# Expert row tiles of 256 instead of 128, products in halves of 64 stationary columns, and the whole shared expert ahead of the tiles

**Trace summary.** One profiled execution on the slowest core, in us unless ns is written; L12 is line 12 of the kernel. 1 busy time (PEld: TensorE's weight loads), 2 busy tenths in 40 slices (PEclk: granted clock), 3 DMA queues, 4 the chain that ended last, 5 costly groups with the idle time before them and its releaser, 6 DMA issues.

```text
span 242.1 us, 5698 instructions
## 1 busy us (share of the span) xinstructions
PE 220.7 (91%) x1637; PEld 178.8 (74%) x1637; DVE 165.5 (68%) x574; ACT 133.0 (55%) x335; POOL 115.7 (48%) x188
## 2 busy tenths in 40 slices
PE   5988899999999999999999977999999999999930
PEld 4864566666666657556869857999999999999820
DVE  2686687979987878788766850676657676766154
ACT  2228676767474757756624322666666666666400
POOL 2626415163548584757747730244455544546300
PEclk9999999999999999999999997999999999999995
DMA  5983808172405030121031132222232222211295
GB/s 190 350 275 97 238 1 262 51 238 73 136 22 156 17 99 5 50 73 38 22 122 45 60 113 56 68 69 66 76 86 67 68 70 77 69 45 37 47 326 180
DMA packets 23712, 25.06 MB, mean 104 GB/s; under 512 B 4025, under 2 KB 18186, under 8 KB 23682
## 3 DMA queue, kind: packets, MB, share of 16 engines
q1 hardware_dynamic: 20596, 19.61, 27.4%
q0 software_dynamic: 2272, 4.72, 6.0%
q10 hardware_dynamic: 814, 0.37, 0.5%
HBM read 17.84 MB, written 6.85 MB: 102 GB/s over the span
## 4 chain that ended last, share of the span: by engine, by line
PE 74%; DVE 10%; DMA 6%; ACT 3%; issue 2%; SPq 1%; ACTq 1%; POOL 0%; POOLq 0%; DVEq 0%
PE ps L950 14%; PE ps L962 14%; PE ps L763 10%; PE ps L728 9%; PE ps L746 6%; PE ps L884 4%; DVE mx L1051 3%; PE ps L696 3%; DMA eo<-expert_out_scratch 3%; PE ps L938 2%; DVE mx L1054 2%; ACT probs L561 1%; PE ps L710 1%; DVE pT L1062 1%; DMA rows<-in_L_ffn_sb_dram 1%
## 5 line engine op out<-in xcount | busy, mean ns | idle before, releaser
L536 POOL DMA_INDIRECT expert_out_scratch<-ysw,xg x39 | 37.3, 957 | 47.8 <-DVE ysw L1257 47.5
L465 POOL DMA_INDIRECT sorted_scratch<-yr,sloti x32 | 32.2, 1007 | 23.8 <-DVE sloti L1138 16.4
L1264 DVE TENSOR_SCALAR hT<-ps,bT 128x128 f32<-128x128 f32 x78 | 23.8, 346 | 27.9 <-PE ps L950 27.7
L950 PE MATMUL ps<-tx,w 128*128 128x128 f32 x312 | 41.9, 277 | 0.3 <-DVE xa L1144 0.3
L962 PE MATMUL ps<-W,hT 128*128 x312 | 41.2, 275 | 0.0
L950 PEld LDWEIGHTS ps<-tx,w 128*128 128x128 f32 x312 | 38.6, 194 | 0.4 <-DVE xa L1144 0.4
L962 PEld LDWEIGHTS ps<-W,hT 128*128 128x128 f32 x312 | 38.0, 192 | 0.0
L571 ACT COPY pT<-ps 128x512 f32<-128x512 f32 (+2 forms) x48 | 23.4, 545 | 14.3 <-PE ps L746 14.1
L667 ACT ACTIVATE hT<-ps,bT 128x128 f32<-128x128 f32 x78 | 24.5, 363 | 11.8 <-PE ps L950 11.7
L746 PE MATMUL ps<-ident,probs 128*128 128x128 f32 x208 | 30.3, 279 | 0.3 <-ACT pT L571 0.3
L728 PE MATMUL ps<-cT,q 64*128 64x512 f32 (+2 forms) x128 | 26.9, 526 | 2.2 <-ACT probs L561 2.2
(11 more groups left out here) (183 smaller groups left out, 365.6 us busy)
## 6 DMA issues: line engine op xcount, KB each, us to landing
W<-in_L_ffn_ew_dram SPq DMA_DIRECT2D x16, 256.0 KB, 4.7
craw<-in_ctx_dram SPq DMA_DIRECT2D x8, 384.0 KB
cpv<-in_ctx_dram SPq DMA_DIRECT2D x8, 384.0 KB
xg<-sorted_scratch SPq DMA_DIRECT2D x39, 66.0 KB, 1.9
eo<-expert_out_scratch SPq DMA_DIRECT2D x8, 256.0 KB, 5.0
out_dram<-xa SPq DMA_DIRECT2D x4, 256.0 KB, 2.9
xa<-in_x_dram SPq DMA_DIRECT2D x1, 768.0 KB, 5.7
expert_out_scratch<-ysw,xg POOLq DMA_INDIRECT x39
```

What stands on the lines that cost most here:

```text
L465: gp.indirect_dma_start(xs_d, bass.IndirectOffsetOnAxis(sloti[b % 2][:, s, k:k + 1], 0), yr[b % YB][:, s, k, :], None).then_inc(sorted_in[ ...
L536: gp.indirect_dma_start(eo_d, bass.IndirectOffsetOnAxis(xg[t % XG][:, DST:DST + 1].bitcast(U32), 0), ysw[t % YW][:], None).then_inc(scatte ...
L950: last = mm(ps[:, 1 + 2 * (t % 2) + j // 2, (j % 2) * P:(j % 2 + 1) * P], w1[t % 3][:, j * P:(j + 1) * P], tx[t % 2][:], start=True, stop= ...
L1264: last = v.tensor_scalar(hT[t % 2][:, j, :], ps[:, 2 + 2 * (t % 2), (j - 2) * P:(j - 1) * P], bT[:, j, bass.ds(e[-1], 1)], 0.0, ALU.add, A ...
```

**Timings so far.**

- median of 3 runs: 242.76 us (242.53 to 243.75)
- the profiled execution: 243.8 us, with a span of 242.1 us
- PE (TensorE matmul) busy: 220.7 us, 91%
- DVE (VectorE) busy: 165.5 us, 68%
- ACT (ScalarE) busy: 133.0 us, 55%
- POOL (GpSimd) busy: 115.7 us, 48%
- first tile's transpose starts: 146.88 us
- last tile's product ends, and the step behind it on the chain starts: 223.98 us
- granted TensorE clock: 1.00 of 2.4 GHz in nearly all stretches, 0.91 from 142 to 160 us

**Reference program.**

```python
x = x + attention(layernorm(x), ctx)          # scores 256 x 1601 per batch, float32
h = layernorm(x)
normed = h * rsqrt(mean(h * h) + 1e-8) * norm_weight
shared = relu(normed @ sw1 + sb1) @ sw2 + sb2
probs = sigmoid(normed @ router_w.T)
scores, idx = top_k(probs, 2)
w = scores / (sum(scores) + 1e-6)
for each expert e:                             # ew1[e]: 128 x 512, ew2[e]: 512 x 128
    eo[e] = relu(normed @ ew1[e] + eb1[e]) @ ew2[e] + eb2[e]
out = x + shared + sum over the two experts of w * eo
```

**Patch.** A tile holds 256 sorted rows; there are 4096/256 + 7 = 23 of them. Both products of an expert now have the tile's rows as the moving operand (256 columns) and the weights as the stationary one, each block of 128 stationary columns in two halves of 64 that write different halves of the partitions. The second product so comes out transposed: VectorE adds the bias (now one value per partition) into `yT`, TensorE transposes it back, ScalarE applies the routing weight. Two scatters of 128 rows follow for each tile. VectorE copies all of an expert's weights for a tile (`w12`, 1024 columns) and not only the first matrix (`w1`, 512). The shared expert's second product is turned around in the same way (512 moving columns, bias in `turned_sum`, transposes in `back`), and all 16 of its steps stand ahead of the tiles or between the first three. The attention's queries product is halved too. The blank rows are made and written at a later batch, and there are more of them.

```diff
-    R = T + P
+    TW = 2 * P
+    R = T + TW
     ROW = D + 4
     DST, WT = D, D + 1
     YB = 3
-    SLT = TOPK * T // P + E - 1
+    SLT = TOPK * T // TW + E - 1
     G = 6
     SLG = (SLT + 3 + G - 1) // G
-    XG = 10
+    XG = 8
     YW = 4
-    ZT = E + E
+    ZE = 2 * E
+    ZT = ZE + 2 * (E - 1)
...
-        xg = [sb(f"xg{i}", [P, ROW]) for i in range(XG)]
-        tx = [sb(f"tx{i}", [P, P]) for i in range(2)]
-        w1 = [sb(f"w1{i}", [P, H]) for i in range(3)]
-        hT = [sb(f"hT{i}", [P, HB, P]) for i in range(2)]
-        b2w = [sb(f"b2w{i}", [P, D]) for i in range(3)]
-        ysw = [sb(f"ysw{i}", [P, D]) for i in range(YW)]
-        b2B = sb("b2B", [P, E, D])
+        xg = [sb(f"xg{i}", [P, 2, ROW]) for i in range(XG)]
+        tx = [sb(f"tx{i}", [P, TW]) for i in range(2)]
+        w12 = [sb(f"w12{i}", [P, 2 * H]) for i in range(3)]
+        hT = [sb(f"hT{i}", [P, HB, TW]) for i in range(2)]
+        yT = [sb(f"yT{i}", [P, TW]) for i in range(2)]
+        ysw = [sb(f"ysw{i}", [P, 2, D]) for i in range(YW)]
...
-        LATE = SH - HB
-        SUM_BANK = [4, 5, 4, 7]
+        SUM_BANK = [4, 5, 4, 6]
...
-                if b == 0:
+                if b == 3:
                     sp.wait_ge(zero_out, 1)
-                    nc.sync.dma_start(xs_d[E * R:E * R + E * P, :].rearrange("(j p) d -> p j d", p=P),
-                                      blank[:, E:ZT, :]).then_inc(zero_in, 16)
+                    nc.sync.dma_start(xs_d[E * R:E * R + (E - 1) * TW, :].rearrange("(j p) d -> p j d", p=P),
+                                      blank[:, ZE:ZT, :]).then_inc(zero_in, 16)
...
-                nc.sync.dma_start(xg[i % XG][:], xs_d[bass.ds(r, P), :]).then_inc(xg_in[i % XG], 16)
+                    sp.wait_ge(scattered[(i - XG) % YW], 32 * ((i - XG) // YW + 1))
+                nc.sync.dma_start(xg[i % XG][:], xs_d[bass.ds(r, TW), :].rearrange("(p s) d -> p s d", s=2)).then_inc(xg_in[i % XG], 16)
...
-                pool.wait_ge(ty_out, t + 1)
-                gp.indirect_dma_start(eo_d, bass.IndirectOffsetOnAxis(xg[t % XG][:, DST:DST + 1].bitcast(U32), 0),
-                                      ysw[t % YW][:], None).then_inc(scattered[t % YW], 16)
+                for s in range(2):
+                    pool.wait_ge(ty_out, 2 * t + s + 1)
+                    gp.indirect_dma_start(eo_d, bass.IndirectOffsetOnAxis(xg[t % XG][:, s, DST:DST + 1].bitcast(U32), 0),
+                                          ysw[t % YW][:, s, :], None).then_inc(scattered[t % YW], 16)
...
+            def turned_sum(c):
+
+                act.wait_ge(rest_in, 16 * 7)
+                act.wait_ge(down_done, HB * (c + 1))
+                wait(act, back_full, c)
+                a.activation(shT[:], ps[:, SUM_BANK[c], :], ACT.Identity, bias=sb2c[:]).then_inc(turned_out, 1)
...
-            for n in range(8, LATE):
+            turned_sum(0)
+            for n in range(8, 12):
                 relu_shared(n)
                 fill_tail(n - 8 + E // 2)
+                if n == 10:
+                    turned_sum(1)
+            for n in range(12, SH):
+                relu_shared(n)
+                if n == 14:
+                    turned_sum(2)
...
-                    a.activation(tx[i % 2][:], ps[:, 7 * (i % 2), 0:P], ACT.Copy, scale=cols[:, NW:NW + 1]).then_inc(tx_out, 1)
+                    a.activation(tx[i % 2][:], ps[:, 7 * (i % 2), 0:TW], ACT.Copy, scale=cols[:, NW:NW + 1]).then_inc(tx_out, 1)
                 if there(i - 1):
                     t = i - 1
                     act.wait_ge(tup_full, 2 * t + 1)
                     wait(act, td_full, t - 1)
                     for j in range(2):
-                        last = a.activation(hT[t % 2][:, j, :], ps[:, 1 + 2 * (t % 2), j * P:(j + 1) * P], ACT.Relu,
+                        last = a.activation(hT[t % 2][:, j, :], ps[:, 1 + 2 * (t % 2), j * TW:(j + 1) * TW], ACT.Relu,
                                             bias=bT[:, j, bass.ds(e[-1], 1)])
                     last.then_inc(thA_out, 1)
-                    wait(act, ty_out, t - 2)
-                    a.activation(b2w[t % 3][:], b2B[:, e[-1], :], ACT.Copy, scale=xg[t % XG][:, WT:WT + 1]).then_inc(b2w_out, 1)
-
-            act.wait_ge(bias_in, 16)
-            slot_tiles(act, cycle, e0, 0)
-
-
-            for n in range(LATE, SH):
-                relu_shared(n)
+                if there(i - 3):
+                    t = i - 3
+                    act.wait_ge(ty_full, t + 1)
+                    if t >= YW:
+                        act.wait_ge(scattered[t % YW], 32 * (t // YW))
+                    for s in range(2):
+                        a.activation(ysw[t % YW][:, s, :], ps[:, 6, s * P:(s + 1) * P], ACT.Copy,
+                                     scale=xg[t % XG][:, s, WT:WT + 1]).then_inc(ty_out, 1)
+
+            cycle(0, window(e0, 0))
+            cycle(1, window(e0, 1))
+            turned_sum(NC - 1)
+            slot_tiles(act, cycle, e0, 2)
...
-                mm(MJ, wqk[:, 0:2 * KD], xnT[:], start=True, stop=True).then_inc(q_full, 1)
+                for m in range(0, P, MH):
+                    last = mm(MJ[m:m + MH], wqk[:, m:m + MH], xnT[:], start=True, stop=True)
+                last.then_inc(q_full, 1)
...
-                k = SUM_BANK[c]
-                if j == 0 and c >= 2:
-                    pe.wait_ge(shared_out, c - 1)
+                if j == 0 and c == 2:
+                    pe.wait_ge(shared_out, 1)
+                if j == 0 and c == 3:
+                    pe.wait_ge(lg_out, B)
                 pe.wait_ge(relu_out, n + 1)
-                if j == 0:
-                    mm(ps[:, k, :], ones[1][0:2, :], sb2hl[:].rearrange("p t d -> p (t d)"), start=True, stop=False)
+                for m in range(0, P, MH):
+                    last = mm(ps[m:m + MH, SUM_BANK[c], :], w2s[:, j, m:m + MH], sh[j][:], start=(j == 0), stop=(j == HB - 1))
+                last.then_inc(down_done, 1)
+
+            def back(c):
+
+                pe.wait_ge(turned_out, c + 1)
                 for t in range(CH // P):
-                    last = mm(ps[:, k, t * P:(t + 1) * P], sh[j][:, t * P:(t + 1) * P], w2s[:, j, :],
-                              start=False, stop=(j == HB - 1 and t == CH // P - 1))
-                last.then_inc(down_done, 1)
+                    last = tr(ps[:, SUM_BANK[c], t * P:(t + 1) * P], shT[:, t * P:(t + 1) * P], ident[:])
+                last.then_inc(back_full, 1)
...
             up(8)
-            for n in range(9, LATE):
+            back(0)
+            for n in range(9, 13):
                 down(n - 4)
                 up(n)
-            down(LATE - 4)
-
-            def cycle(i, e):
+            up(13)
+            back(1)
+            for n in range(14, SH):
+                down(n - 5)
+                up(n)
+            down(11)
+            down(12)
+
+            def cycle(i):
                 if there(i):
                     pe.wait_ge(xg_in[i % XG], 16 * (i // XG + 1))
                     wait(pe, tx_out, i - 1)
-                    tr(ps[:, 7 * (i % 2), 0:P], xg[i % XG][:, 0:D], ident[:]).then_inc(tx_full, 1)
+                    for s in range(2):
+                        last = tr(ps[:, 7 * (i % 2), s * P:(s + 1) * P], xg[i % XG][:, s, 0:D], ident[:])
+                    last.then_inc(tx_full, 1)
                 if there(i - 1):
                     t = i - 1
                     pe.wait_ge(tx_out, t + 1)
-                    pe.wait_ge(w1_out, t + 1)
+                    pe.wait_ge(w12_out, t + 1)
                     for j in range(HB):
                         if j == 0:
                             wait(pe, thA_out, t - 1)
@@ -947,39 +982,44 @@
                             wait(pe, thB_out, t - 1)
                             if t == 1:
                                 pe.wait_ge(shared_out, NC - 1)
-                        last = mm(ps[:, 1 + 2 * (t % 2) + j // 2, (j % 2) * P:(j % 2 + 1) * P],
-                                  w1[t % 3][:, j * P:(j + 1) * P], tx[t % 2][:], start=True, stop=True)
+                        for m in range(0, P, MH):
+                            last = mm(ps[m:m + MH, 1 + 2 * (t % 2) + j // 2, (j % 2) * TW:(j % 2 + 1) * TW],
+                                      w12[t % 3][:, j * P + m:j * P + m + MH], tx[t % 2][:], start=True, stop=True)
                         if j % 2 == 1:
                             last.then_inc(tup_full, 1)
+                if there(i - 3):
+                    t = i - 3
+                    pe.wait_ge(yT_ev, t + 1)
+                    wait(pe, ty_out, 2 * t)
+                    if t == 0:
+                        pe.wait_ge(shared_out, NC)
+                    for s in range(2):
+                        last = tr(ps[:, 6, s * P:(s + 1) * P], yT[t % 2][:, s * P:(s + 1) * P], ident[:])
+                    last.then_inc(ty_full, 1)
                 if there(i - 2):
                     t = i - 2
-                    wait(pe, ty_out, t - 1)
+                    wait(pe, yT_ev, t)
```

(151 more changed lines are left out.)

**After the run.** The edit cost 14.5% of the run time.

The kernel after takes 279.21 us (median, 276.36 to 280.68), against 242.90 us for the kernel before on the same chip: a ratio of 1.145, with a 95% interval of 1.136 to 1.154. It is 36 us slower. The forecast was 271 us, in a range that ended at 279, so the median lies at the very edge of the range.

The account below looks back on a forecast made before the run. The prediction took TensorE to bound the kernel where the change acts. It summed 242.8 us + 22 (tiles) + 5 (shared expert) + 2 (end) - 1 (regained in the first tiles' bubbles) = 271 us, range 262 to 279 us.

Parts of the forecast that it names:

- The direction and the main limit: Whole kernel: slower by over 0.5% with chance 0.92; TensorE bounds the tiles, which hold more padding, VectorE and ScalarE behind.
- the price of a tile in halves: Tiles: eight pairs of halves, 3.5 to 3.85 us, plus four transposes, 0.44 us: about 4.15 us, adding 22 us over 23.
- The shared expert's term: Ahead of the tiles: steps 12 to 15, no longer hidden, add 5 us, with 3.3 us falling into the first tile's wait.
- The end: After the last tile: bias, transpose back and second scatter make it some 2 us longer.
- The strongest way to the other side: Tiles: uninterrupted pairs of halves stream at twice attention's pace, 2.4 us a tile, kernel near 230 us; faster has chance 0.06.

**Why the prediction was right in direction and 8 us short.**

**The direction and the main limit were right.** The forecast said that TensorE bounds the tiles before and after, that they hold more padding rows, and that VectorE and ScalarE stay behind TensorE. The chain of waits in the tiles of the kernel after holds nothing but TensorE: 4.49 us a tile, where 39 small tiles took 1.89 us each. The stretch from the product that counts each expert's rows, with which the tiles' addresses are made, to the read back of the results took 93.1 us before and 128.7 us after. Of these 35.6 us more the tiles make 29.6 us (103.3 against 73.7 us).

**The causes of the 35.6 us, undone step by step:**

| part of the change | by the stretch between count and read back |
|---|---|
| 5888 rows in tiles instead of 4992 | 13.2 us (the kernel before with seven more blank tiles) |
| products in halves of 64 columns | 12.6 us (full-width products put back) |
| second product turned, transposed back | 4.9 us (product as before put back, on top of full width) |
| shared expert's last chunk ahead of the tiles | 4.6 to 4.9 us (chunk put behind the tiles, without and with the halves) |

They add up to 35.3 to 35.6 us. So two causes of nearly the same size make most of the loss. The first is padding: the kernel always runs seven tiles more than its 4096 rows fill, for the ragged ends of eight experts, and these tiles are now twice as large: 23 x 256 rows are 18% more than 39 x 128, and a blank row costs what a real one does (13.2 us). The second is the price of the halves (12.6 us). With the halves, the turned product and the late chunk all undone, the kernel with 256-row tiles took 258.85 us, still 15.7 us over the kernel before: the larger tile alone gives next to nothing back, 3.73 us for 256 rows against 2 x 1.89 us, since TensorE was already streaming without gaps.

**The step that failed is the price of a tile in halves.** The forecast took 4.15 us for a tile, eight products in halves and four transposes, and 4.49 us were measured; 0.34 us times 23 is 7.9 us. It read a pair of halves from attention, where three pairs took 1.44 us, as 0.48 us each, averaged that down towards the 0.45 us of full products, and priced four transposes at 0.11 us each. The products came close, 2 x 1.88 = 3.76 us against some 3.7; the four transposes took 2 x 0.37 = 0.74 us against 0.44, and with full-width products beside them the same four took 0.44 us. The same 1.44 us are three pairs at the full pace of 0.43 us and 0.15 us for passing from one width to the other, and the forecast had no term for this passing on the transposes' side. The weight loads show the place. In the timeline of the kernel after:

```profile
206.85 0.20 PEld L997 LDWEIGHTS ps<-ident,yT 128*128 128x128 f32 x2 [0.39 <-issue]
206.85 0.44 PE L997 MATMUL ps<-ident,yT 128*128 128x128 f32 x2
207.22 1.49 PEld L1008 LDWEIGHTS ps<-hT,w 128*64 128x64 f32 x16 [0.17 <-issue]
207.22 1.95 PE L1008 MATMUL ps<-hT,w 128*64 128x256 f32 x16
```

A weight load (PEld) begins at the same time as the matmul that it serves, after an idle stretch that no semaphore ended ("issue"). In the kernel with only halves in its tiles it begins 0.21 and 0.11 us earlier, under the work before it:

```profile
206.61 0.58 PEld L973 LDWEIGHTS ps<-ident,xg 128*64 128x64 f32 x8
206.82 0.61 PE L973 MATMUL ps<-ident,xg 128*64 128x128 f32 x8
207.15 1.55 PEld L988 LDWEIGHTS ps<-tx,w 128*64 128x64 f32 x16
207.26 1.90 PE L988 MATMUL ps<-tx,w 128*64 128x256 f32 x16
```

A tile has four such changes: full transposes, halved products, full transposes, halved products. That is 4 x 0.15 = 0.6 us, 23 times. With full products put back the tile fell by 0.59 us, and with the transposes written as halved products (276.86 us) a group of products fell from 1.88 to 1.73 us with not an instruction of its own changed. The Trainium skill states, in TensorEngine Tiling (Array Packing) under Key Properties, that changing the tiling mode, and not just the tile, drains TensorE. The traces agree, with 0.15 us for each change. By that rule the forecast would have counted one payment for each of the four groups of a tile. How much of the 0.15 us is waiting for the work before it to end and how much is the late weight load was not separated.

The Trainium skill says in TensorEngine Tiling (Array Packing), under Gotcha 2: Feature Incompatibilities, that column tiling excludes transpose mode for float32 inputs; no run here shows it. It bears on the kernel of 276.86 us, which used products instead.

**The shared expert's term was right in size, not in its parts.** The forecast said 5 us for what no longer hides behind the last scatter. With the last chunk put back behind the tiles the kernel took 274.28 us, and 4.9 us less in the stretch. The first tile starts 16.9 us after the count instead of 11.7, and the DMA wait of 3.3 us ahead of it is filled, as forecast. But the forecast took one up and one down at the 1.59 us of the kernel before. In the new form, with down in halves, they take 1.90 us from start to start in the kernel after:

```profile
138.87 1.08 PE L906 MATMUL ps<-sh,w2s 128*64 128x512 f32 x4
...
140.77 1.08 PE L906 MATMUL ps<-sh,w2s 128*64 128x512 f32 x4
```

That is two changes of width more, here without a transpose between them. Against it stands, among others, that the bias product of each chunk, 0.42 us, is gone, which the sum did not hold either. That the term came out at 5 us is in part luck.

**The end was forecast 2 us longer and is not.** From the last tile's product to the read back it is 5.5 us (256.63 to 262.13) instead of 4.3, for the bias, the transpose back and the second scatter. But from there to the end it is 12.4 us instead of 13.8. Why the read back and the stores go faster was not tested. Nothing of the forecast 2 us is left, so the 7.9 us of the tiles and the 8 us between 271 and 279 agree in part by chance: the measured terms are 29.6 us for the tiles, less 0.4 regained in the first and last of them, 5.2 us for the later first tile, and 0.3 us less at the end. They make 34.1 us, and the other 2.2 us of the 36.3 between the medians are in no profile; the part ahead of the count, where executions differ by up to 4 us, has room for them.

**The strongest way to the other side did not occur.** It had halves stream at twice the pace of attention once nothing but pairs follows, for a tile of 2.4 us. With nothing but pairs in the tile a group of four products took 1.73 us, the same as in full width, and the tile 4.33 us. Two halves side by side only make up for the split.

**What to carry to other kernels.**

Count the rows that a tile size computes, and not the tiles, before making tiles larger: on an engine that already streams without gaps, fewer and larger instructions save next to nothing (here 0.05 us for 256 rows), and every padding row is paid in full. Splitting a full 128-column product into two halves won nothing here even at best, and each change between full and halved stationary blocks cost 0.15 us; where halves are needed, put them together in long runs, and read a price per item from a group only after taking off what the group pays once. Work that hides under a drain at the end of a kernel costs its length when it is moved to the front, except for the waits that it fills there; here that was 5 us.

**What the runs showed of the hardware that was not expected.**

- A change between 128-column and 64-column stationary blocks cost 0.15 us each way. In long runs of either width four products of 128 x 128 by 256 columns took 1.73 us.
- A wait of 3.3 us of TensorE before the first tile was followed by a stretch of 5 us at a granted clock of 0.70; with shared-expert work in the wait the clock stayed at 1.00. But the work was not needed for that: in two kernels with the last chunk behind the tiles again, TensorE waited 2.27 and 2.63 us before the first tile, and the granted clock of the 5 us from 147 us on was 1.00. Filling the wait did not pay either: with the chunk behind the tiles the stretch from the count of rows to the read back was 4.9 us shorter.
